# Linear attention of the second layer: one sequence at a time, block-diagonal 128x128 products and one scan in place of quadrant products, pairs of sequences and four doubling steps

### Which function is being tuned?

```python
def _L1_attn_ref(x, Wqk, bqk, Wv, bv, Wn, bn, Wo, bo):
    qk = x @ Wqk + bqk
    v = x @ Wv + bv
    n = x @ Wn + bn
    qk = qk.reshape(b, s, 2, NUM_HEADS, HEAD_DIM)
    q, k = (qk[:, :, 0], qk[:, :, 1])
    v = v.reshape(b, s, NUM_HEADS, V_DIM)
    scores = jnp.einsum('bthd,bshd->bhts', q, k)
    mask = jnp.tril(jnp.ones((s, s), dtype=scores.dtype))
    n_exp = jnp.exp(jnp.transpose(n, (0, 2, 1)))
    attn = scores * mask / n_exp[:, :, :, None]
    ctx = jnp.einsum('bhts,bshd->bthd', attn, v)
    return ctx.reshape(b, s, D_MODEL) @ Wo + bo
...
xn = _layernorm(x, axis=-1)
x = x + _L1_attn_ref(xn, ...) + _L1_ffn_ref(xn, ...)
```

### Which lines change?

The phase goes sequence by sequence, one ahead of the other, and each has four PSUM banks of its own. K, v and the running sums are each copied by ScalarE four times, each copy scaled by a mask of one quadrant, to a block-diagonal 128x128 matrix for each chunk; scores, context and the part from earlier chunks are then one full product each, the last two added up in the same bank. The chunk index becomes the innermost one of k, v and the sums, so weights are read with a stride of 16 elements. The running sums are one scan by VectorE, with zeros in `inside` where a new row begins. The scores are masked in two instructions of 1024 columns, and the heads are picked in four instructions of 512 columns. LayerNorm moves from VectorE to ScalarE, the addition of the output's bias to GpSimd; the gather reads its indices in place, up to three sequences ahead. All loops over sequences are unrolled.

```diff
-            def scores(b, q, u):
-
-                return mm(bank[u // QUARTER % 2][b][quad(q), bass.ts(u % QUARTER, P)], qkv[b][quad(q), 1, u],
-                   q_sub[b][quad(q), u].rearrange("p s d -> p (s d)"), start=True, stop=True)
...
+            def states(n):
+                b = n % 2
+                pe.wait_ge(k_turned, START + n + 1)
+                for u in range(NCH):
+                    for q in range(QD):
+                        ins = mm(bank[b][quad(q), 3].rearrange("p (d c) -> p d c", c=NCH)[:, :, u], kv[b][quad(q), 0, :, u], kv[b][quad(q), 1, :, u],
+                                 start=True, stop=True)
+                ins.then_inc(kv_made, 1)
+
+            def scores(n, g):
+                b = n % 2
+                for u in range(GROUP * g, GROUP * (g + 1)):
+                    ins = mm(bank[b][:, g, bass.ts(u % GROUP, P)], k_diag[b][:].rearrange("p q d c -> p (q d) c")[:, :, u],
+                             q_sub[b][:, u].rearrange("p s d -> p (s d)"), start=True, stop=True)
+                ins.then_inc(scores_made, 1)
+
+            def context(n):
+
+                b = n % 2
+                pe.wait_ge(v_placed, START + n + 1)
+                for h in range(2):
+                    pe.wait_ge(scores_kept, START + 2 * n + h + 1)
+                    for u in range(HALF * h, HALF * (h + 1)):
+                        mm(bank[b][:, u // GROUP, bass.ts(u % GROUP, P)], v_diag[b][:].rearrange("p q d c -> p (q d) c")[:, :, u],
+                           score[b][:, u].rearrange("p s d -> p (s d)"), start=u % GROUP == 0, stop=True,
+                           skip_group_check=True)
+                pe.wait_ge(z_placed, START + n + 1)
+                for u in range(1, NCH):
+                    ins = mm(bank[b][:, u // GROUP, bass.ts(u % GROUP, P)], z_diag[b][:].rearrange("p q d c -> p (q d) c")[:, :, u - 1],
+                             q_sub[b][:, u].rearrange("p s d -> p (s d)"), start=False, stop=True,
+                             skip_group_check=True)
+                ins.then_inc(ctx_made, 1)
...
+            for n in range(-1, N):
+                b = n % 2
+                if n >= 0:
+                    states(n)
+                    pe.wait_ge(k_placed, START + n + 1)
+                    pe.wait_ge(q_ready, START + n + 1)
+                    scores(n, 0)
+                    pe.wait_ge(logits_kept, START + n + 1)
+                    scores(n, 1)
+                    pe.wait_ge(norm_ready, START + n + 1)
+                    scores(n, 2)
+                if n + 1 < N:
+                    transposes(n + 1)
+                if n >= 1:
+                    output(n - 1)
+                if n >= 0:
+                    pe.wait_ge(sums_ready, START + n + 1)
+                    scores(n, 3)
+                if n + 1 < N:
+                    project(n + 1)
+                if n >= 0:
+                    context(n)
...
+            def place(n, signal, dst, src, placed):
+
+                act.wait_ge(signal, START + n + 1)
+                for q in range(QD):
+                    ins = nc.scalar.activation(dst[n % 2][:, q], src, ACT.Copy, scale=in_quad[:, q:q + 1])
+                ins.then_inc(placed, 1)
...
+            for n in range(-1, N):
+                if n + 1 < N:
+                    keep_xnT(n + 1)
+                if n >= 0:
+                    place(n, sums_ready, z_diag, sums[n % 2][:], z_placed)
+                if n + 1 < N:
+                    project(n + 1)
+                    place(n + 1, v_turned, v_diag, kv[1 - n % 2][:, 1], v_placed)
+                if n + 2 < N:
+                    layernorm(n + 2)
...
-            def add_up(b):
-
-                for lv in range(4):
-                    reach = 1 << lv
-                    old, new = sums[lv % 2], sums[1 - lv % 2]
-                    own.step(Ve.tensor_copy(new[b][:, 0:reach], old[b][:, 0:reach]))
-                    own.link(Ve.tensor_tensor(new[b][:, reach:NCH], old[b][:, reach:NCH],
-                                              old[b][:, 0:NCH - reach], ALU.add))
-                dve.sem_inc(sums_ready[b], 1)
...
+                Ve.tensor_tensor_scan(sums[b][:].rearrange("p d c -> p (d c)"), inside[:].rearrange("p d c -> p (d c)"),
+                                      bank[b][:, 3], 0.0, ALU.mult, ALU.add).then_inc(sums_ready, 1)
...
+            for n in range(-1, N + 1):
+                if n >= 1:
+                    pick(n - 1)
+                if 0 <= n < N:
+                    add_up(n)
+                    keep_scores(n, 0)
+                if n >= 1:
+                    add_x2(n - 1)
+                if 0 <= n < N:
+                    keep_scores(n, 1)
+                if n + 2 < N:
+                    combine(n + 2)
+                if n + 1 < N:
+                    tokens_first(n + 1)
+                    keep_logits(n + 1)
+                if n + 2 < N:
+                    shifts(n + 2)
```

More of the change, by code:

```diff
@@ L2095, in phase_linear @@
         half = sb("neg_half", [P, TILES])
-        index = sb2("index1", [P, TILES, 2], U32)
-        share = sb2("share1", [P, TILES, 2])
+        inside = sb("inside", [P, C, NCH])
         got = [sb2(f"got{k}", [P, TILES, D]) for k in range(2)]
         x_new = sb2("x2new", [P, TILES, D])
-        x2 = sb2("x2s", [P, TILES, D])
+        x2 = [sb(f"x2s{b}", [P, TILES, D]) for b in range(3)]
         x3 = sb2("x3s", [P, TILES, D])
@@ L2108, in phase_linear @@
         qkv = sb2("qkv1", [P, 3, NCH, C])
+        in_quad = sb("in_quad", [P, QD])
+        bias_k = sb("bias_k", [P, QD])
         norm = sb2("norm1", [P, NCH, C])
-        kv = sb2("kv1", [P, 2, NCH, C])
+        kv = sb2("kv1", [P, 2, C, NCH])
         q_sub = sb2("q_sub", [P, NCH, SUB, C])
-        score = [sb2(f"score{k}", [P, QUARTER, SUB, C]) for k in range(2)]
-        sums = [sb2(f"zsum{k}", [P, NCH, C]) for k in range(2)]
+        k_diag = sb2("k_diag", [P, QD, C, NCH])
+        v_diag = sb2("v_diag", [P, QD, C, NCH])
+        z_diag = sb2("z_diag", [P, QD, C, NCH])
+        score = sb2("score", [P, NCH, SUB, C])
+        sums = sb2("zsum", [P, C, NCH])
         ctxT = sb2("ctxT", [P, NCH, C])
-        bank = [[ctx.enter_context(nc.psum_tensor(f"bank{k}_{b}", [P, 512], F32)) for b in range(2)] for k in range(4)]
+        bank = [ctx.enter_context(nc.psum_tensor(f"bank_{b}", [P, 4, 512], F32)) for b in range(2)]
         const_in = sem("lin_const_in")
@@ L2121, in phase_linear @@
         set_up = sem("lin_set_up")
-        index_ready = sem2("lin_index")
         gathered = keep["gathered"]
         x_in = sem2("lin_x_in")
[L2125 to L2128, removed]
-        xn_stored = sem2("lin_xn_stored")
[L2130 to L2144, removed]
+        stats_ready = sem("lin_stats")
+        rstd_ready = sem("lin_rstd")
+        shift_ready = sem("lin_shift")
+        x2_ready = sem("lin_x2")
+        xn_ready = sem("lin_xn")
+        xn_stored = sem2("lin_xn_stored")
+        xnT_made = sem("lin_xnT_made")
+        xnT_ready = sem("lin_xnT")
+        logits_made = sem("lin_logits_made")
+        logits_kept = sem("lin_logits_kept")
+        proj_made = sem("lin_proj_made")
+        k_kept = sem("lin_k_kept")
+        v_kept = sem("lin_v_kept")
+        q_kept = sem("lin_q_kept")
+        q_ready = sem("lin_q_ready")
+        norm_ready = sem("lin_norm_ready")
+        v_turned = sem("lin_v_turned")
+        k_turned = sem("lin_k_turned")
+        k_placed = sem("lin_k_placed")
+        v_placed = sem("lin_v_placed")
+        z_placed = sem("lin_z_placed")
+        kv_made = sem("lin_kv_made")
+        sums_ready = sem("sums_ready")
+        scores_made = sem("lin_scores_made")
+        scores_kept = sem("lin_scores_kept")
+        ctx_made = sem("lin_ctx_made")
+        picked = sem("lin_picked")
+        ctx_ready = sem("ctx_ready")
+        out_made = sem("lin_out_made")
+        x3_ready = sem("x3_ready")
         x3_stored = sem2("x3_stored")
@@ L2160, in rows, with load, store_xn, store_x3 @@
             def rows(name, n):
[L2161 to L2166, removed]
+                return dram[name][n:n + 1].rearrange("a (t p) d -> p (a t) d", p=P)
+            def load(n):
+                if n >= 2:
+                    sp.wait_ge(x2_ready, START + n - 1)
+                    sp.wait_ge(xn_ready, START + n - 1)
+                sp.dma_start(x_new[n % 2][:], rows("x1", n)).then_inc(x_in[n % 2], 16)
             def side_by_side(n, k):
                 return both_rows(dram).rearrange("(s t p) (k d) -> s p t k d", t=TILES, p=P, k=2)[
[L2170 to L2180, removed]
+                    n:n + 1, :, :, k].rearrange("a p t d -> p (a t) d")
+            def store_xn(n):
+                sp.wait_ge(xn_ready, START + n + 1)
+                sp.dma_start(side_by_side(n, 0), xn[n % 2][:]).then_inc(xn_stored[n % 2], 16)
+            def store_x3(n):
+                sp.wait_ge(x3_ready, START + n + 1)
```

(232 more changed lines are left out.)

144 lines of the change are left out of this document (55 added, 89 removed).

### Where does the old version spend its time?

The page is one execution under the profiler, slowest core; times in us unless marked ns, Lnnn a source line. Parts: engine busy times, 40 slices in busy tenths (PEclk is TensorE's granted clock), DMA queues, the critical chain, the costliest instruction groups (busy, mean ns, idle before and its releaser), DMA issues. The chain is left out here.

```text
span 2125.2 us, 62584 instructions
## 1 busy us (share of the span) xinstructions
PE 1555.1 (73%) x25598; PEld 1208.8 (57%) x25598; DVE 1239.1 (58%) x2619; ACT 737.2 (35%) x1202; POOL 683.6 (32%) x651
## 2 busy tenths in 40 slices
PE   6667469578777787783299999747777777549785
PEld 2333224277776777782267777535556566448675
DVE  5877553244677786777544444346767777664332
ACT  3666412255444544452233333222221211032221
POOL 2001000154546654652200000153333330007776
PEclk8888779788879887886599999867878878879998
DMA  5343320123233234323144444321111111007664
GB/s 177 121 158 148 126 75 0 45 65 94 79 89 107 60 102 111 87 66 79 45 140 145 140 140 144 101 56 52 52 37 52 52 47 32 24 25 210 189 188 116
DMA packets 275841, 200.49 MB, mean 94 GB/s; under 512 B 89355, under 2 KB 243980, under 8 KB 272160
## 3 DMA queue, kind: packets, MB, share of 16 engines
q1 hardware_dynamic: 259584, 155.14, 25.1%
q0 software_dynamic: 16032, 41.98, 6.4%
HBM read 117.35 MB, written 68.16 MB: 87 GB/s over the span
## 5 line engine op out<-in xcount | busy, mean ns | idle before, releaser
L1233 PE MATMUL psA<-arows,pair_p 64*64 64x64 f32 (+1 forms) x5120 | 206.3, 245 | 27.5 <-ACT arows L888 12.2
L1233 PEld LDWEIGHTS psA<-arows,pair_p 64*64 64x64 f32 x5120 | 196.4, 162 | 38.8 <-issue 36.2
L2491 PE MATMUL bank<-score,kv 32*32 32x128 f32 x2048 | 126.0, 324 | 67.2 <-DVEq L2366 64.8
L1711 ACT ACTIVATE relu_l<-psEH_l 128x512 f32<-128x512 f32 x160 | 95.5, 597 | 180.3 <-PE psEH_l L1779 180.3
L1736 DVE TENSOR_TENSOR ehid_l<-relu_l 128x512 f32<-128x512 f32 x160 | 110.8, 693 | 69.8 <-ACT relu_l L1711 67.7
L1790 PE MATMUL psY_l<-w_down_l,ehid_l 128*128 128x128 f32 x1280 | 149.3, 275 | 0.0
L2214 POOL DMA_INDIRECT got<-scratch_rows,index x128 | 130.8, 1022 | 54.6 <-issue 38.1
L1779 PE MATMUL psEH_l<-rowsT_l,w_up_l 128*128 128x512 f32 x320 | 146.6, 601 | 1.7 <-ACT rowsT_l L1700 1.7
L1790 PEld LDWEIGHTS psY_l<-w_down_l,ehid_l 128*128 128x128 f32 x1280 | 146.1, 192 | 0.5 <-issue 0.5
L877 ACT ACTIVATE pair_p<-powT,side 128x512 f32<-128x512 f32 x160 | 106.6, 714 | 110.2 <-DVE powT L1039 89.4
L818 POOL DMA_INDIRECT scratch_slots<-xnr,slot x128 | 125.0, 976 | 37.0 <-issue 36.1
(11 more groups left out here) (262 smaller groups left out, 3533.2 us busy)
## 6 DMA issues: line engine op xcount, KB each, us to landing
scratch_head<-head SPq DMA_DIRECT2D x16, 1024.0 KB, 3.9
head_t<-scratch_head SPq DMA_DIRECT2D x16, 768.0 KB
scratch_slots<-zeros POOLq DMA_DIRECT2D x10, 1024.0 KB, 5.6
rows_l<-scratch_slots SPq DMA_DIRECT2D x40, 256.0 KB, 3.0
w_up_l<-in_w_fc SPq DMA_DIRECT2D x40, 256.0 KB, 2.7
w_down_l<-in_w_down SPq DMA_DIRECT2D x40, 256.0 KB, 3.0
scratch_rows<-outs_l SPq DMA_DIRECT2D x40, 256.0 KB, 2.9
w_up_x<-in_w_fc SPq DMA_DIRECT2D x40, 256.0 KB
```

Source lines behind the costliest of these rows:

```text
L1233: ins = mm(psA[b][half(s), u, part], left[half(s), u].rearrange("p k d -> p (k d)"), right[half(s), u, part], start=True, stop=True)
L1711: nc.scalar.activation(relu[b][:, m], psH[:, m], ACT.Relu).then_inc(relu_ready[b], 1)
L2491: ins = mm(bank[2][b][quad(q), bass.ts(u % QUARTER, P)], kv[b][quad(q), 1, u], score[j % 2][b][quad(q), u % QUARTER].rearrange("p s d -> p ...
```

### How long did it take before?

| | |
|---|---|
| median of 3 runs | 2109.31 us (2105.55 to 2110.87) |
| the profiled execution's own time | 2126.88 us |
| its span | 2125.2 us |
| busy in the span | PE 1555.1 us (73%), DVE 1239.1 us (58%), ACT 737.2 us (35%), POOL 683.6 us (32%) |
| mean granted clock of TensorE | 0.84 |

### Did it help?

The kernel now needs 3.6% more time.

The changed kernel takes 2186.78 us (median of 4 runs, 2185.44 to 2188.23), beside 2110.09 us for the kernel before (2105.55 to 2117.33): a ratio of 1.036, 95% interval 1.033 to 1.039. It is slower by 77 us.

What follows compares the result with a forecast made beforehand. TensorE was taken to bound the linear attention: 19.8 us a sequence, 21.5 at clock 0.92, plus 1.5 of waits, 23 against 26. Saving 51 us over 16 sequences and 10 at the start gave 2048 us, range 2012 to 2115.

Steps and rivals of the forecast that it cites:

- The price of a full product: Scores, context and sums on TensorE: 47 full 128x128 products a sequence at 0.26 us each, 12.3 us.
- 1.7 us that had been added for the clock: TensorE's work per sequence: 19.8 us at the full clock becomes 21.5 us at a granted clock near 0.92.
- A slip in the working: Final sum over the linear attention's sequences: 16 x 3.2 us taken as 51 us saved, from 26 to 23 us each.
- The strongest way to the other side: Linear attention: clock stays at 0.75 or stride-16 weights load more slowly; 29 us a sequence, 2154 us; slower had chance 0.17.
- TensorE as the engine that sets the end: Linear attention: TensorE bounds each sequence at 19.8 us full clock, above ScalarE's some 14 and VectorE's estimated 14.
- A higher clock: TensorE in the linear attention, nearly without gaps: granted clock near 0.92 instead of 0.80.
- The wait for the k copies: Projection: router products wait for ScalarE's copies of k, 1.5 us a sequence.
- The start: Start of the linear attention: shorter by an estimated 10 us.

### Why was the prediction wrong?

The main cause: the change makes TensorE read the weights of 47 full products a sequence at a stride of 16 elements, and a product then takes 0.44 us where one of the same shape with consecutive weights takes 0.22 to 0.23. That is 20.8 us of a 32.0 us turn, where a sequence took 26 us in all before. With the weights read from consecutive elements and nothing else changed the kernel took 2059.3 us, below the 2110 us of the kernel before; with the right output and the chunk index outermost in the copies, 2060.8 us.

- **The price of a full product** is the step that failed. The prediction took 0.26 us from the output projection's products, whose weights lie in a row, and counted 47 x 0.26 = 12.3 us. They took 20.8 us. The 8.5 us of difference, times 16 sequences, are 136 of the 139 us between 2048 and 2187. The other misses in the turn are small and nearly cancel: 1.6 us more of wait, 0.4 of state products, against 1.7 us that had been added for the clock. The shape of a product was read from the row, the layout of its weights was not. (A slip in the working changes little: 26 less 23 us is 3.0 us a sequence, not 3.2, so 48 us and not 51.)
- **The strongest way to the other side** did name weights that load more slowly at this stride, and that is what happened. No row had a price for it, so its 2154 us, outside the stated range of 2012 to 2115, were worked out from a lower clock instead, and slower had a chance of 0.17. The clock did not stay at 0.75: it was 0.89 to 0.98 in stretches of 30 us.
- **TensorE as the engine that sets the end** was right: busy for 26.9 of 30 us. VectorE was put at 14 us a sequence and needs 13 to 14 in a turn; the waits of the context on VectorE and of the state products on instructions went (64.8 and 24.9 us before, next to nothing now), as forecast.
- **A higher clock** came as forecast, but bought little. In the changed kernel the context ran behind a pause at a granted clock of 0.78 (1608.33 to 1616.2 us) and the sums' products at 1.00, at 0.44 us a product both. Over all its turns the context's products took 0.44 us where the clock was at 0.50 and 0.44 us where it was at 1.00. Dividing all of TensorE's work by the clock was wrong for products that it does not speed up.
- **The wait for the k copies** was foreseen at 1.5 us and is 3.1 us, for copies of k written at a stride come 1.04 us apart (four in 4.15 us), where the mask copies of the kernel before came 0.64 us apart (64 in 40.9 us); four times the difference is 1.6 us. With the router products after the context the kernel took 2129.5 us: 57 us back, and still 0.9% above the kernel before, so this is the second term.
- **The start** was put 10 us shorter by estimate. From GpSimd's first instruction to the first state product it was 48.1 us (1373.0 to 1421.1) and is 37.5 us (1362.4 to 1399.9).

The two terms account for the turn: with both taken away it is 18.4 us and the kernel 1978.6 us. They are not quite additive: 127 us for the stride alone, 57 us for the wait alone, 208 us for both. The 24 us more go with the clock: with consecutive weights and the pause ahead of it the context had 122 products at the lower clock, at 0.43 us and not 0.23, which is 25 us; strided products took 0.44 us at either level, so there the lower clock had cost next to nothing.

### What carries over to other kernels?

A product is priced by a row with the same shape and the same layout of its weights; if no row has that layout, bound the price from both sides before summing. When a scan or a copy wants one index innermost and TensorE another, pay for the stride on the engine that has time left: put on ScalarE's copies of the sums it lengthened a wait by 0.5 us a turn (3.66 us beside 3.12), on TensorE's weights it costs some 10 us a turn. And a pause of TensorE, here some 3 us in each turn, costs its own length and then the lower clock of the products behind it, if these are of the kind that the clock speeds up.

### What did the runs show of the hardware?

- The time of a 128x128 float32 product with 128 columns by the stride of its weights: 0.23 us at 1 element, 0.24 at 2, 0.47 at 4, 0.48 at 8, 0.44 at 16 (2, 4 and 8 in one run, each in another group of products). The Trainium skill, in "SBUF — State Buffer", section "Door 1: The DMA port swizzle", says that SBUF has lines of 16 bytes and that it takes at least two accesses to a line to run at full bandwidth. The measurement agrees with this: a stride of 2 floats, two to a line, is nearly free, and one of 4 floats, one to a line, costs double. The same section of the Trainium skill counts 4 float32 as how far one can stride for free; the 0.47 us at a stride of 4 does not bear that out. Why 16 is a little cheaper than 4 and 8 was not tried.
- Strided products took the same at both levels of the clock: the context's came 0.44 us apart at a granted clock of 0.50 and 0.44 us apart at 1.00 (changed kernel). With consecutive weights and the same wait they came 0.43 and 0.23 us apart. So the stride doubled the price of a product at 2.4 GHz and added next to nothing at 1.2 GHz. What in the read of the weights sets the 0.44 us was not tried further.
- The granted clock fell to 0.50 once in each of the 15 turns of the changed kernel that have the wait of 3.1 us, and as often with consecutive weights and this wait: in it or within 2.5 us behind it. With strided weights and no wait it still fell in 10 of these turns; with consecutive weights and no wait it fell in none. So the clock fell with the pause here, and with strided products even without one.
- ScalarE's copies of 512 elements a partition at a stride of 16: 1.04 us when written so (k, out of PSUM), where with the chunk index outermost they took 0.70 us (four in 2.81 us); 1.10 us when read so (the sums, four in 4.42 us), beside 0.64 us when both sides lie alike (the sums in the changed kernel, four in 2.56 us).
- The small state products took 1.96 us a sequence with both operands at a stride of 16 and 1.23 us with consecutive ones, while their results went to PSUM at a stride of 16 in both.
